# Rows of the sums in DRAM 64 words long instead of 49

## What was changed

Each row of `sums` has 64 words, and the rows of the `agg` tiles from which the scatter-adds read have 64 words too; words 49 to 63 are zero, set once. A scatter-add writes the whole row. The clearing tile and its transfers, and the fetches and tiles of the last stage, are 64 words wide per row as well. GpSimd gets two small memsets at the start, and the semaphore counts that include them go up by two.

```diff
+SD = 64
-ARENA = 14096
+ARENA = 14636
-    sums = nc.dram_tensor("sums", (SUM_ROWS, S), F32, kind="Internal").ap()
+    sums = nc.dram_tensor("sums", (SUM_ROWS, SD), F32, kind="Internal").ap()
-        clear = carve(CLEAR_J * S)
+        clear = carve(CLEAR_J * SD)
-        agg = [carve3(C, S) for _ in range(2)]
+        agg = [carve3(C, SD) for _ in range(2)]
-        agg_t = [carve3(CJ, S) for _ in range(TRING)]
+        agg_t = [carve3(CJ, SD) for _ in range(TRING)]
             nc.gpsimd.memset(clear, 0.0).then_inc(s_clear, 1)
+            for q in range(2):
+                nc.gpsimd.memset(agg[q][:, :, S:SD], 0.0).then_inc(s_cst, 1)
-            pool.wait_ge(s_cst, 11)
+            pool.wait_ge(s_cst, 13)
-            zeros = clear.rearrange("p (a k) -> p a k", a=1).broadcast_to([P, CLEAR_REP, CLEAR_J * S])
+            zeros = clear.rearrange("p (a k) -> p a k", a=1).broadcast_to([P, CLEAR_REP, CLEAR_J * SD])
-                act.dma_start(sums.rearrange("(p j) c -> p (j c)", p=P)[:, n * big * S:(n + 1) * big * S].rearrange(
+                act.dma_start(sums.rearrange("(p j) c -> p (j c)", p=P)[:, n * big * SD:(n + 1) * big * SD].rearrange(
-                nc.scalar.activation(agg[f % 2], p_agg[:, 0:C * S].rearrange("p (t k) -> p t k", k=S),
+                nc.scalar.activation(agg[f % 2][:, :, 0:S], p_agg[:, 0:C * S].rearrange("p (t k) -> p t k", k=S),
-            dve.wait_ge(s_cst, 16)
+            dve.wait_ge(s_cst, 18)
-            pe.wait_ge(s_cst, 16)
+            pe.wait_ge(s_cst, 18)
```

## What the kernel has to compute

```python
gate = jax.nn.silu(edge_attr @ W1.T + b1) @ W2.T + b2
ei = emb[atom_z[src]]
ej = emb[atom_z[dst]]
gate = gate + jnp.sum(ei * (ej @ adaptW.T), axis=-1, keepdims=True)
cw = jnp.where(distances < 6.0, 0.5 * (jnp.cos(jnp.pi * distances / 6.0) + 1.0), 0.0)
mj = node_mult[dst]
msg = gate * h[dst] * (cw * mj)[:, None]
agg = jax.ops.segment_sum(msg, src, num_segments=N)      # N = 100000, 48 columns
tot = jax.ops.segment_sum(mj, src, num_segments=N)       # the 49th column
agg = agg / jnp.clip(tot, 1e-08, None)[:, None]
y = layernorm(h + agg) * gamma + beta
out = layernorm(h + y)
```

## The kernel as it stood

| what | value |
|---|---|
| median of 3 runs | 1006.45 us (1004.01 to 1008.97) |
| span of the profiled execution | 1006.5 us |
| GpSimd (POOL) busy | 776.6 us, 77% |
| TensorE (PE) busy | 635.6 us, 63% |
| VectorE (DVE) busy | 629.5 us, 63% |
| ScalarE (ACT) busy | 497.8 us, 49% |
| scatter-adds on GpSimd, L418, x196 | 318.2 us, mean 1624 ns |
| gathers on GpSimd, L404, x196 | 195.6 us, mean 998 ns |
| clearing transfers, x28 | 686.0 KB each, median 13.0 us to landing |
| fetches of the sums, x45 and x45 | 220.5 KB and 196.0 KB, median 2.8 us to landing |

### One profiled run, no edit

One profiled execution on the slowest core, in us unless ns is written; L12 is line 12 of the kernel. 1 busy time (PEld: TensorE's weight loads), 2 busy tenths in 40 slices (PEclk: granted clock), 3 DMA queues, 4 the chain that ended last, 5 costly groups with the idle time before them and its releaser, 6 DMA issues.

```text
span 1006.5 us, 14862 instructions
## 1 busy us (share of the span) xinstructions
PE 635.6 (63%) x3098; PEld 482.2 (48%) x3098; DVE 629.5 (63%) x2213; ACT 497.8 (49%) x1466; POOL 776.6 (77%) x551
## 2 busy tenths in 40 slices
PE   0057665666567766666666666654048888888885
PEld 0046665555556656555555666553024444444442
DVE  1155555555555555555555555544089999999995
ACT  0046444434344444433434444431038888888888
POOL 7006777777777777777777787775499999999993
PEclk9997556665666556655666565666579999999998
DMA  9954333444444444444344443321234444444432
GB/s 319 414 199 106 65 65 68 76 76 76 76 77 76 76 65 66 69 74 76 76 76 76 76 76 71 66 14 8 31 113 133 136 165 137 161 142 163 139 133 99
DMA packets 84977, 105.91 MB, mean 105 GB/s; under 512 B 44242, under 2 KB 63074, under 8 KB 84962
## 3 DMA queue, kind: packets, MB, share of 16 engines
q1 hardware_dynamic: 45168, 74.98, 24.7%
q0 software_dynamic: 34496, 9.96, 13.6%
q10 hardware_dynamic: 5298, 20.81, 5.2%
HBM read 61.92 MB, written 43.79 MB: 105 GB/s over the span
## 4 chain that ended last, share of the span: by engine, by line
issue 36%; POOL 27%; DMA 15%; DVE 12%; ACT 3%; PE 2%; POOLq 1%; DVEq 0%; SPq 0%; ACTq 0%
POOL sums L418 16%; DMA sums<-arena 15%; POOL arena L404 11%; DVE vsum L777 3%; DVE ss L789 2%; DVE arena L820 1%; DVE arena L824 1%; DVE rs L795 1%; ACT arena L562 1%; DVE rt L811 1%; DVE rs L816 1%; PE ps L947 0%; DVE rm L801 0%; PE ps L889 0%; DMA arena<-sums 0%
## 5 line engine op out<-in xcount | busy, mean ns | idle before, releaser
L418 POOL DMA_INDIRECT sums<-arena x196 | 318.2, 1624 | 99.3 <-issue 60.8
L404 POOL DMA_INDIRECT arena<-in_table,arena x196 | 195.6, 998 | 105.5 <-issue 97.6
L506 ACT ACTIVATE arena<-ps,arena 128x512 bf16<-128x512 f32 x49 | 33.6, 687 | 315.8 <-PE ps L847 313.5
L677 DVE CAST arena<-arena 128x4 bf16<-128x4 int32 x49 | 10.8, 220 | 247.9 <-DMA arena<-in_table,arena 247.0
L847 PE MATMUL ps<-arena 128*128 128x128 bf16 x196 | 29.5, 305 | 209.3 <-DVE arena L677 209.3
L562 ACT ACTIVATE arena<-ps,rs 128x48 f32<-128x48 f32 x644 | 141.1, 340 | 0.0
L499 ACT ACTIVATE arena<-arena 128x512 bf16<-128x512 int32 x196 | 130.6, 727 | 11.3 <-issue 11.3
L889 PE MATMUL ps<-arena 128*128 128x196 bf16 x784 | 127.2, 350 | 0.2
L847 PEld LDWEIGHTS ps<-arena 128*128 128x128 bf16 x196 | 17.2, 131 | 223.4 <-DVE arena L677 165.9
L889 PEld LDWEIGHTS ps<-arena 128*128 128x128 bf16 x784 | 110.3, 143 | 8.2 <-issue 0.5
L454 POOL TENSOR_TENSOR arena<-arena,rt 128x816 f32<-128x816 f32 x46 | 105.6, 2295 | 5.7 <-DVE rt L811 5.7
(11 more groups left out here) (111 smaller groups left out, 1415.7 us busy)
## 6 DMA issues: line engine op xcount, KB each, us to landing
sums<-arena ACTq DMA_DIRECT2D x28, 686.0 KB, 13.0
out<-arena SPq DMA_DIRECT2D x45, 408.0 KB, 2.6
xc<-in_x SPq DMA_DIRECT2D x44, 408.0 KB, 4.4
arena<-in_src_row SPq DMA_DIRECT2D x49, 256.0 KB, 3.4
arena<-sums SPq DMA_DIRECT2D x45, 220.5 KB, 2.8
arena<-sums SPq DMA_DIRECT2D x45, 196.0 KB, 2.8
arena<-in_attr SPq DMA_DIRECT2D x49, 80.0 KB, 4.0
arena<-in_table,arena POOLq DMA_INDIRECT x196, 2.5
```

Of the source, the lines that this page charges most:

```text
L404: pool.indirect_dma_start(tg[r][:, t, :], None, table, bass.IndirectOffsetOnAxis(ap=col[r][:, t:t + 1], axis=0)).then_inc(s_tg[r], 16)
L418: pool.indirect_dma_start(sums, bass.IndirectOffsetOnAxis(ap=idx[r][:, t:t + 1], axis=0), agg[q][:, t, :], None, compute_op=ALU.add).then_ ...
```

## Expected

The prediction took byte-paced clear issuing on ScalarE's queue to bound the start and GpSimd to set the loop's pace. Its sum was 1006.5 + 10 - 1, about 1015 us, with a range of 1003 to 1024 us.

## On the chip

New time over old: 1.0111, so slower.

The changed kernel takes 1018.38 us (median of 4 runs, 1016.38 to 1019.27) against 1007.03 us before (4 runs, 1004.01 to 1008.97). The ratio is 1.0111, with a 95% interval of 1.009 to 1.0132: slower by 1.1%, or 11.4 us. The forecast was 1015 us, between 1003 and 1024.

The account below looks back on a forecast made before the run.

Parts of the forecast that it names:

- 10 us at the start, from 14.7 us of extra clearing: Clearing at the start: 6.0 MB more, 14.7 us at 410 GB/s; with 9 transfers in flight, issuing ends 10 us later.
- All of it on the path: From the first scatter-add on: GpSimd issues nearly without a break, so all 10 us of the start's delay lengthen the kernel.
- Nothing from the scatter-adds but 1 us off: Chunk loop: a scatter-add still takes 1.61 us of GpSimd; 1 us off because wider, aligned rows may land sooner or later.
- The rival, some 30 us less by earlier landing: Loop and closing scatter pairs: aligned rows land sooner, most of 28.7 us waits goes, 987 us; faster by over 0.5%: chance 0.13.
- Nothing from the fetches: Last stage: fetches grow by 31% but run ahead, with a DMA share of 0.42; no change expected.

## Afterwards

### Why the prediction was right

**The main cause.** Rows of 64 words make 6.0 MB more to clear, and ScalarE's own instruction queue issues the clears ahead of its first activation. The DMA engines are full, so issuing is paced by bytes: it ends at 53.55 us instead of 44.44, and the first scatter-add starts at 88.7 us instead of 79.6. With the clears alone made as long, in the kernel with rows of 49 words, the time was 1016.08 us against 1007.39 us. With all bytes of the changed kernel kept and only ScalarE's first activation, a sine that VectorE's set-up waits for, moved from behind the 28th clear to behind the 21st, the first scatter-add started 10.7 us earlier (78.0 us) and the time was 1006.99 us against 1007.55 us: against the changed kernel (1018.38 us) that is 11.4 us less, so a delay at the start is worth its whole length. The wider rows in the loop and the last stage are not the main cause; they seem to cost some 3 us, as told below.

**10 us at the start, from 14.7 us of extra clearing.** Right. The prediction reckoned that some 9 transfers are in flight when issuing ends, so that issuing moves by 19 transfers' growth, 10 us. It moved by 9.1 us. The stream went on at 426 GB/s instead of the assumed 410 and ended 12.8 us later (73.4 against 60.6) instead of 14.7. From the end of issuing to the end of the stream it moved 8.4 MB (19.85 us at about 425 GB/s), which is 9.2 transfers, as before. The Trainium skill (DMA: Bandwidth & Descriptors, section Specifications) puts the fabric ceiling at 435 GB/s; this trace is near it and below, with 426 to 427 GB/s in stretches of 10 us between 40 and 70 us, and agrees so far as that goes.

**All of it on the path.** Right. The prediction took GpSimd, which issues nearly without a break from its first scatter-add on, to pass the whole delay on. The rest of the kernel starts later by the same 9.1 us and gives nothing back that the timed runs could show. It was also right that the stream's own end, 73.4 us, is not what holds the first scatter-add of the change, which waits for VectorE until 88.7 us. That bound lies next behind it, though. With the sine ahead of the last 26 clears (1012.08 us) and with the sine behind the 21st (1006.99 us) the first scatter-add was held up by the last clears, by about 1 and 2.5 us, until 81.9 and 78.0 us.

**Nothing from the scatter-adds but 1 us off.** The first part is right for GpSimd's own time: 1609 ns for each against 1608, with 31% more bytes. The 1 us, taken off because wider, aligned rows might land sooner, was a guess with no basis: with rows of 63 words, which straddle boundaries as 49 do, the kernel took 1018.58 us against 1018.38 us with 64. The single pair of traces would have suggested a gain, with a loop of 640.4 us against 643.8 and 20.6 us of waits for landed scatter-adds against 28.7. But the traced execution of the change was the fastest of its four and that of the kernel before a slow one, and rows of 63 words had a loop of 642.7 us with a nearly equal time. By the Trainium skill (DMA: Bandwidth & Descriptors, Specifications), transfers below 512 bytes are done by read-modify-write; rows of 196, 252 and 256 bytes are all below that. No run here shows the read-modify-write itself; the equal times at 252 and 256 bytes do not speak against it.

**The rival, some 30 us less by earlier landing.** The prediction named one way to a faster kernel: aligned rows land so much sooner that most of GpSimd's waits go and the closing pairs of scatter-adds lose 1 us each. It did not come. The waits for landed scatter-adds were 20.6 us against 28.7 in single traces, but no time of any kernel here shows a gain from it, and the waits for landing behind the closing pairs are 3.08 to 3.18 us in the chain after and 3.13 to 3.41 us before; the means of nine are 0.07 us apart instead of the 1 us that this way needs.

**Nothing from the fetches.** Nearly right. They land in 3.0 and 3.2 us instead of 2.8, and from the last scatter-add to the end it is 284.1 us instead of 283.1.

**The size.** The change cost 11.4 us, the terms of the forecast add up to 9 (10 less 1). The start was sized well: the first scatter-add moved by 9.1 us, and the clearing alone cost 8.7 us (interval 5.7 to 11.7). What is missing is what the wider rows do behind the start, which the prediction put at -1. The median time less the start of the first scatter-add is 929.0 to 931.2 us in the five kernels with wide rows that were run and 926.4 and 927.4 in the two with 49 words. This points to some 3 us on the other side of zero. It is not isolated, and where in the loop or the last stage most of it lies is open.

### What to carry to other kernels

Before bytes are added to a bulk transfer, look at who issues it: where an engine issues it from its own queue ahead of its first computation, and the DMA engines are full, the bytes are waited for by that engine, even if nothing needs the data yet. Moving one small activation some transfers forward, so that the other engines' set-up runs while the rest is issued, was worth about 11 us in this kernel with the byte count untouched. Not further forward than it pays: with the activation ahead of the last 26 clears ScalarE waited for that activation's input until 20 us, the DMA engines moved 211 GB/s from 10 to 20 us instead of 358, and only 6 us of the 11 were won. Judge differences of a few us in one pair of traces only after looking at how far executions of one kernel lie apart.

### What was not expected of the hardware

ScalarE's queue held its engine with about nine bulk transfers outstanding, at 686 KB (16.2 us at 410 GB/s is 6.6 MB, or 9.4 transfers) as at 896 KB (9.2 transfers): what is bounded there is not the bytes. When the last part of the clearing was given out as only four transfers of 1,344 KB, each made of 896 pieces instead of 128, three of them held the queue for 18.83 us. Fewer issues did not mean a shorter hold-up. What the bound counts, pieces or something else, was not isolated.

The full DMA engines moved clears at slightly different rates by the piece that one partition writes. From 30 to 60 us it was 423 to 428 GB/s with pieces of 7,168 bytes (64-word rows) and 421 to 425 with 5,632, but 408 to 416 with 5,488 (49-word rows), 416 to 421 with 7,056 (63-word rows) and 416 to 419 with 7,252. The two fast ones are the multiples of 512 bytes, at a gain of some 2% over 7,056 and 7,252 bytes and 3% over 5,488, which is part of why the stream grew by 12.8 us and not by 14.7. In those two the pieces also lie at multiples of 512 bytes from the start of the array, and in the others most do not, so length and position cannot be told apart. The cause was not isolated.
